# Two projection pieces at a time, with the low part of the kept weights as two 64-row products

## The chip, the cores and the metric

The kernel runs on one NeuronCore of a Trainium2 chip. The metric is the device time of one execution in microseconds. Engines run side by side, each through its own instruction queue in program order, and meet only at semaphores: TensorE (PE, with its weight loads shown as PEld), VectorE (DVE), ScalarE (ACT), GpSimd (POOL), and SyncE (SP), which issues the DMAs.

## What is computed

The input x has 64 batches of 128 x 2048 (channels x time steps, f32). Cut to what matters:

```python
def _L0_cond_ref(x, condition, weights):          # weights (16, 128, 128)
    W = weights[condition]                        # one 128x128 matrix per batch
    return jnp.einsum('bct,bcd->bdt', x, W)       # "projection"

def _L0_ffn_ref(hidden_states, router_weight, router_bias, expert_bias):
    flat = hidden_states.reshape(T, H)            # 64*128 rows of 2048
    logits = jnp.einsum('th,eh->te', flat, router_weight) + router_bias   # 64 experts
    scores = jax.nn.softmax(logits, axis=-1)
    topk_w, topk_idx = jax.lax.top_k(scores, 8)
    w_sum = topk_w.sum(axis=-1, keepdims=True)
    w_dense = zeros.at[rows, topk_idx].add(topk_w)
    bias_mix = jnp.einsum('te,eh->th', w_dense, expert_bias)
    return flat * w_sum + bias_mix

x = x + _L0_ffn_ref(_L0_cond_ref(x, ...), ...)
```

## The kernel before

Products are made exact enough in fp32r by splitting each f32 operand into a high and a low part. Two batches (r = 0, 1) make one item; 32 items go through a pipeline three steps deep, and each step is cut into eight slots v = 0 to 7. A batch's 2048 columns are four pieces of 512. In a step, item i is *new* (its x is transposed in PSUM, split, and multiplied by the router), item i-1 is *mid* (router scores, top 8, softmax, transposed kept weights), and item i-2 is *old* (projection, finish, store). Slot v of the old item is piece n = v % 4 of batch r = v // 4. There are 34 steps, 30 of them with all three kinds of item.

What one slot holds on each engine, in program order (`step` in each engine's block):

- PE: `transposes(v)` (L266, four 128x128 transposes of x into one of four PSUM banks `xt_ps`), then at v = 3 `score` (L302), at v = 7 `turn_kept` (L311), then `project(v)` (L327 to L333), then at v = 1 `turn_z` (L293), and at v = 0, 2, 4, 6 `route` (eight products at L279).
- ACT: `xt_high(v)` (L378, high part of the transposed x), `exponentials` at v = 4, and the high part of x (L386) or of the kept weights (L411) at some slots.
- DVE: `xt_low(v)` (L452, low part of the transposed x), then at v = 7 `kept_low` (L507), at v = 2 `z_sum`, at v = 3 `add_bias` (L465), at v = 5 `keep` (L486, L490), then `finish(v)` (L520), then at v = 3 `top`, at v = 5 `norm` (L498, L502).
- POOL: `x_low` (L601, low part of x) and the choice of the batch's weights.

The projection of a piece is five products of 512 columns into one of two PSUM banks, `p_ps[n % 2]`. Three are for W: high x high, high x low, low x high. Two are for the experts: `expert_hl` holds the experts' high part in rows 0 to 63 and their low part in rows 64 to 127, and `kept_t_hi` and `kept_t_lo` hold the 64 kept weights twice, so that L332 gives kept_hi x (high + low) and L333 gives kept_lo x (high + low). `finish(v)` reads the bank and writes the output tile. A bank may be written again only when the piece before it in that bank is finished, which L321 waits for:

```python
pe.wait_ge(x_lo_ready, PIECES * b + n + 1)
wait(pe, finished, PIECES * b + n - 1)
acc = p_ps[n % 2][:, :]
```

A transpose bank is written again when `xt_low` of four slots before is done (L263). SP loads x eight batches deep and stores each half batch when it is finished.

Of the kernel before, what the change touches and what calls it, by code (L numbers as in the profile page):

```python
# [33 lines left out]
F32 = mybir.dt.float32  # L34
F32R = mybir.dt.float32r
# [5 lines left out]
P = 128  # L41
PIECE = 512
# [5 lines left out]
def adaln_router(nc, x, condition, weights, router_weight, router_bias, expert_bias, out):  # L48
    B, C, T = x.shape
    S, _, D = weights.shape  # L50
    E = router_weight.shape[0]
    PIECES = T // PIECE
# [8 lines left out]
    with ExitStack() as ctx:  # L61
        def sb(name, shape, dt=F32):
            return ctx.enter_context(nc.sbuf_tensor(name, shape, dt))
# [10 lines left out]
        bias_sb = sb("bias_sb", [P, E])  # L74
        router_hl = sb("router_hl", [P, TB, 2, E], F32R)
        expert_hl = sb("expert_hl", [P, T], F32R)
        w_all_hl = sb("w_all_hl", [P, 2, S, D], F32R)

        x_sb = sb("x_sb", [P, XRING, T])
        x_hi = sb("x_hi", [P, 2, T], F32R)  # L80
        x_lo = sb("x_lo", [P, 2, T], F32R)
# [7 lines left out]
        kept_t_hi = sb("kept_t_hi", [P, 2, 2, P], F32R)  # L89
# [83 lines left out]
        def wait(eng, s, value):  # L173

            if is_loop(value) or value > 0:
                eng.wait_ge(s, value)
# [76 lines left out]
        def _(pe):  # L253
# [61 lines left out]
            def project(m, o, v):  # L315


                r, n = v // PIECES, v % PIECES
                b = 8 * m + 2 * o + r
                pe.wait_ge(x_lo_ready, PIECES * b + n + 1)  # L320
                wait(pe, finished, PIECES * b + n - 1)  # L321
                acc = p_ps[n % 2][:, :]
                cols = slice(n * PIECE, (n + 1) * PIECE)
                w = w_hl[:, (2 * o + r) % 8, :, :]
                if n == 0:
                    pe.wait_ge(w_hl_ready, b + 1)
                pe.matmul(acc, w[:, 0, :], x_hi[:, r, cols], start=True, stop=False)  # L327
                pe.matmul(acc, w[:, 0, :], x_lo[:, r, cols], start=False, stop=False)  # L328
                pe.matmul(acc, w[:, 1, :], x_hi[:, r, cols], start=False, stop=False)  # L329
                if v == 0:  # L330
                    pe.wait_ge(kept_t_ready, 4 * m + o + 1)
                pe.matmul(acc, kept_t_hi[:, o % 2, r, :], expert_hl[:, cols], start=False, stop=False)  # L332
                pe.matmul(acc, kept_t_lo[:, o % 2, r, :], expert_hl[:, cols],  # L333
                          start=False, stop=True).then_inc(p_ready, 1)


            pe.wait_ge(ident_ready, 1)
            pe.wait_ge(router_loaded, 16)
# [6 lines left out]
            def step(m, j, new, mid, old):  # L345
                i = UNROLL + j
                for v in range(SLOTS):
                    if new:
                        transposes(m, i, v)
                    if mid and v == 3:  # L350
                        score(m, i - 1)
                    if mid and v == 7:
                        turn_kept(m, i - 1)
                    if old:
                        if i == 2 and v == 0:
                            pe.wait_ge(expert_ready, 1)
                        project(m, i - 2, v)
                    if mid and v == 1:
                        turn_z(m, i - 1)

                    if mid and v == 0:
                        route(m, i - 1, PIECES - 1)
                    if new and v in ((2, 4, 6) if old else (3, 5, 7)):
                        if i == 0 and v == 3:
                            pe.wait_ge(router_ready, 2)
                        route(m, i, v // 2 - 1)
# [5 lines left out]
        def _(act):  # L372
# [46 lines left out]
            def step(m, j, new, mid, old):  # L419
                i = UNROLL + j  # L420
                for v in range(SLOTS):

                    if i == 0 and v == 7:
                        act.wait_ge(w_loaded, 16)
                        act.copy(w_all_hl[:, 0, :, :], w_all).then_inc(w_all_hi_ready, 1)
                    if i == 1 and v == 4:
                        act.wait_ge(expert_loaded, 32)
                        act.copy(expert_hl[:, :], expert_sb).then_inc(expert_hi_ready, 1)
                    if mid and v == 1:
                        zt_copy(m, i - 1)  # L430
                    if new:
                        xt_high(m, i, v)
                    if mid and v == 7:
                        kept_high(m, i - 1)


                    if old and v in (0, 2):
                        x_high(m, i - 2, 1, v // 2)
                    if mid and v in (5, 6):
                        x_high(m, i - 1, 0, v - 5)  # L440
                    if mid and v == 4:
                        exponentials(m, i - 1)
# [5 lines left out]
        def _(dve):  # L448
# [83 lines left out]
            def step(m, j, new, mid, old):  # L532
                i = UNROLL + j
                for v in range(SLOTS):
# [3 lines left out]
                        dve.tensor_tensor(w_all_hl[:, 1, :, :], w_all, w_all_hl[:, 0, :, :].bitcast(F32),  # L538
                                          ALU.subtract).then_inc(w_all_ready, 1)
                    if i == 1 and v == 5:  # L540
                        dve.wait_ge(expert_hi_ready, 1)
                        dve.tensor_tensor(expert_hl[E:2 * E, :], expert_sb[E:2 * E, :],
                                          expert_hl[E:2 * E, :].bitcast(F32),
                                          ALU.subtract).then_inc(expert_ready, 1)
                    if new:
                        xt_low(m, i, v)
# [91 lines left out]
```

## Time and profile before

| | us |
|---|---|
| two executions | 632.86, 633.47 |
| median | 633.16 |
| span of the profiled execution, first to last instruction | 631.5 |
| median less the profiled span | 1.66 |
| PE busy | 588.9 (93%) |
| DVE busy | 508.1 (80%) |
| POOL busy | 377.1 (60%) |
| ACT busy | 340.7 (54%) |

Only one profiled execution is shown, and it has no time of its own beside its span: what lies around the span is taken as the 1.66 us to the median. A PE product is pipelined: its own duration (0.39 us for 512 columns) overlaps the next one's, so its cost on the engine is the distance from its start to the next start. The same goes for DVE and ACT instructions to a smaller degree.

### The profile page before, as it was taken

How to read it: one execution, taken by the hardware profiler on the slowest of the kernel's cores; microseconds unless marked ns; L12 is line 12 of the kernel's file. 1: busy time of each engine (PE TensorE's matmuls, PEld its weight loads, DVE VectorE, ACT ScalarE, POOL GpSimd, SP SyncE). 2: the span in 40 equal slices, each digit the busy share in tenths (PEclk: the TensorE clock that was granted, in tenths of full speed). 3: DMA queues.
4: the chain of work that ended last, by engine and by line, in shares of the span. 5: the costliest groups of instructions: out<-in, count | busy, mean ns of one | idle time of the engine just before them, and what ended most of it. 6: DMA issues, size and time to landing. Idle time of an engine off the chain costs nothing.

```text
span 631.5 us, 12839 instructions
## 1 busy us (share of the span) xinstructions
PE 588.9 (93%) x3600; PEld 502.0 (79%) x3600; DVE 508.1 (80%) x1092; ACT 340.7 (54%) x645; POOL 377.1 (60%) x391
## 2 busy tenths in 40 slices
PE   6679999999999999999999999999999999999977
PEld 5568888888888888888888888888888888888855
DVE  3768878888888888887788888788888788888884
ACT  3735556556555555565555555645655555556531
POOL 0256665665756565656566666566576556565664
PEclk9879999999999999999999999999999999999998
DMA  8905576566567556567556557656656655656334
GB/s 286 343 39 203 204 261 235 200 233 219 210 237 257 194 213 239 201 224 266 206 209 248 191 209 266 228 204 232 214 208 243 247 196 221 234 200 230 133 133 166
DMA packets 28865, 137.07 MB, mean 217 GB/s; under 512 B 3314, under 2 KB 3314, under 8 KB 20722
## 3 DMA queue, kind: packets, MB, share of 16 engines
q1 hardware_dynamic: 28850, 136.88, 59.7%
q8 instruction: 7, 0.11, 0.1%
q14 instruction: 8, 0.07, 0.0%
HBM read 69.76 MB, written 67.11 MB: 217 GB/s over the span
## 4 chain that ended last, share of the span: by engine, by line
POOL 40%; issue 38%; PE 10%; POOLq 7%; DVE 2%; ACT 1%; DMA 1%; ACTq 0%; DVEq 0%
POOL x_lo L601 35%; POOLq L586 6%; POOL w_sb L591 3%; PE zt_ps L279 2%; POOL w_hl L587 2%; PE xt_ps L266 2%; PE p_ps L327 1%; PE p_ps L332 1%; PE p_ps L328 1%; PE p_ps L333 1%; PE p_ps L329 1%; DMA x_sb<-L_ffn_router_weight 1%; DVE kept_twice L498 1%; POOLq L600 0%; POOLq L587 0%
## 5 line engine op out<-in xcount | busy, mean ns | idle before, releaser
L601 POOL TENSOR_TENSOR x_lo<-x_sb,x_hi 128x512 fp32r<-128x512 f32 x256 | 323.0, 1288 | 206.6 <-ACT x_hi L386 206.6
L378 ACT CAST xt_hi<-xt_ps 128x512 fp32r<-128x512 f32 x256 | 150.0, 587 | 198.9 <-PE xt_ps L266 193.0
L452 DVE TENSOR_TENSOR xt_lo<-xt_ps,xt_hi 128x512 fp32r<-128x512 f32 x256 | 174.9, 685 | 95.4 <-ACT xt_hi L378 95.4
L520 DVE SCALAR_TENSOR_TENSOR out_sb<-p_ps,w_sum,x_sb 128x512 f32<-128x512 f32 x256 | 189.5, 740 | 12.2 <-PE p_ps L333 10.4
L266 PE MATMUL xt_ps<-ident,x_sb 128*128 128x128 f32 x1024 | 155.5, 277 | 0.8 <-DMA x_sb<-x 0.8
L327 PE MATMUL p_ps<-x_hi,w_hl 128*128 128x512 f32 x256 | 122.4, 478 | 15.2 <-DVE out_sb L520 13.5
L386 ACT CAST x_hi<-x_sb 128x1024 fp32r<-128x1024 f32 x128 | 134.4, 1052 | 1.6 <-PE p_ps L333 1.6
L266 PEld LDWEIGHTS xt_ps<-ident,x_sb 128*128 128x128 f32 x1024 | 123.9, 143 | 13.5 <-DMA x_sb<-x 1.2
L279 PE MATMUL zt_ps<-xt_hi,router_hl 128*128 128x256 f32 x512 | 129.4, 285 | 0.9 <-DVE xt_lo L452 0.9
L279 PE MATMUL zt_ps<-xt_lo,router_hl 128*128 128x256 f32 x512 | 129.0, 284 | 0.0
L332 PE MATMUL p_ps<-expert_hl,kept_t_hi 128*128 128x512 f32 x256 | 104.3, 407 | 0.0
L279 PEld LDWEIGHTS zt_ps<-xt_hi,router_hl 128*128 128x128 f32 x512 | 97.8, 191 | 6.6 <-DVE xt_lo L452 1.1
L279 PEld LDWEIGHTS zt_ps<-xt_lo,router_hl 128*128 128x128 f32 x512 | 98.0, 191 | 5.1
L329 PE MATMUL p_ps<-x_hi,w_hl 128*128 128x512 f32 x256 | 101.3, 396 | 0.0
L328 PE MATMUL p_ps<-x_lo,w_hl 128*128 128x512 f32 x256 | 100.9, 394 | 0.0
L333 PE MATMUL p_ps<-expert_hl,kept_t_lo 128*128 128x512 f32 x256 | 100.8, 394 | 0.0
L327 PEld LDWEIGHTS p_ps<-x_hi,w_hl 128*128 128x128 f32 x256 | 48.8, 191 | 24.5 <-issue 21.2
L332 PEld LDWEIGHTS p_ps<-expert_hl,kept_t_hi 128*128 128x128 f32 x256 | 48.2, 188 | 19.6 <-DVE kept_t_lo L507 10.0
L498 DVE TENSOR_SCALAR kept_twice<-e_kept,inv_sums 128x128 f32<-128x128 f32 x64 | 60.0, 977 | 0.0
L329 PEld LDWEIGHTS p_ps<-x_hi,w_hl 128*128 128x128 f32 x256 | 48.4, 189 | 11.0
L333 PEld LDWEIGHTS p_ps<-expert_hl,kept_t_lo 128*128 128x128 f32 x256 | 48.3, 189 | 10.1
L328 PEld LDWEIGHTS p_ps<-x_lo,w_hl 128*128 128x128 f32 x256 | 49.4, 193 | 0.2
(40 smaller groups left out, 357.8 us busy)
## 6 DMA issues: line engine op xcount, KB each, us to landing
out<-out_sb SPq DMA_DIRECT2D x128, 512.0 KB, 3.5
x_sb<-x SPq DMA_DIRECT2D x62, 1024.0 KB, 5.7
x_sb<-x SPq DMA_DIRECT2D x4, 512.0 KB, 7.0
out_sb<-L_ffn_expert_bias SPq DMA_DIRECT2D x2, 512.0 KB, 11.7
x_sb<-L_ffn_router_weight SPq DMA_DIRECT2D x1, 512.0 KB, 5.3
bias_sb<-L_ffn_router_bias SPq DMA_DIRECT2D x1, 32.0 KB, 8.8
cond_sb<-itok_B SPq DMA_DIRECT2D x1, 0.2 KB
out_sb<-L_cond_weights SPq DMA_DIRECT2D x1, 0.5 KB, 10.5
```

The source lines that it names most:

```text
L266: last = pe.transpose(xt_ps[v % 4][:, q * P:(q + 1) * P], x_sb[:, (2 * o + r) % XRING, c0:c0 + P], ident[:, :])
L279: last = pe.matmul(zt_ps[:, 0:2 * P], router_hl[:, t, :, :].rearrange("p a e -> p (a e)"), xt[:, n % 2, q, :, :].rearrange("p r c -> p (r ...
L327: pe.matmul(acc, w[:, 0, :], x_hi[:, r, cols], start=True, stop=False)
L328: pe.matmul(acc, w[:, 0, :], x_lo[:, r, cols], start=False, stop=False)
L329: pe.matmul(acc, w[:, 1, :], x_hi[:, r, cols], start=False, stop=False)
L332: pe.matmul(acc, kept_t_hi[:, o % 2, r, :], expert_hl[:, cols], start=False, stop=False)
L333: pe.matmul(acc, kept_t_lo[:, o % 2, r, :], expert_hl[:, cols], start=False, stop=True).then_inc(p_ready, 1)
L378: act.copy(xt_hi[:, n % 2, :, r, :], xt_ps[v % 4][:, :].rearrange("p (q c) -> p q c", c=P)).then_inc(xt_hi_ready, 1)
L386: act.copy(x_hi[:, r, cols], x_sb[:, (2 * o + r) % XRING, cols]).then_inc(x_hi_ready, 1)
L452: dve.tensor_tensor(xt_lo[:, n % 2, :, r, :], xt_ps[v % 4][:, :].rearrange("p (q c) -> p q c", c=P), xt_hi[:, n % 2, :, r, :].bitcast(F32) ...
L520: dve.scalar_tensor_tensor(out_sb[:, r, cols], p_ps[n % 2][:, :], w_sum[:, o % 2, r:r + 1], x_sb[:, (2 * o + r) % XRING, cols], ALU.mult, ...
L601: pool.tensor_tensor(x_lo[:, r, cols], x_sb[:, (2 * o + r) % XRING, cols], x_hi[:, r, cols].bitcast(F32), ALU.subtract).then_inc(x_lo_read ...
```

## The change

`project` is now called at even slots only and takes two pieces, v and v + 1, each in its own bank. For each piece it issues four products: the three for W and kept_hi x (high + low). Then it issues the two products for kept_lo, one per piece. They use 64 rows: rows 0 to 63 of `kept_t_lo` for the first piece and rows 64 to 127 for the second, against a new tile `expert_hh` that holds the experts' high part in both halves. The term kept_lo x low is no longer computed. The order of the calls in ACT's and DVE's steps is untouched, and so is the place of `transposes` and `route` in PE's.

```diff
@@ tiles
         expert_hl = sb("expert_hl", [P, T], F32R)
+        expert_hh = sb("expert_hh", [P, T], F32R)
@@ project
-                pe.wait_ge(x_lo_ready, PIECES * b + n + 1)
-                wait(pe, finished, PIECES * b + n - 1)
-                acc = p_ps[n % 2][:, :]
-                cols = slice(n * PIECE, (n + 1) * PIECE)
                 w = w_hl[:, (2 * o + r) % 8, :, :]
                 if n == 0:
                     pe.wait_ge(w_hl_ready, b + 1)
-                pe.matmul(acc, w[:, 0, :], x_hi[:, r, cols], start=True, stop=False)
-                pe.matmul(acc, w[:, 0, :], x_lo[:, r, cols], start=False, stop=False)
-                pe.matmul(acc, w[:, 1, :], x_hi[:, r, cols], start=False, stop=False)
-                if v == 0:
-                    pe.wait_ge(kept_t_ready, 4 * m + o + 1)
-                pe.matmul(acc, kept_t_hi[:, o % 2, r, :], expert_hl[:, cols], start=False, stop=False)
-                pe.matmul(acc, kept_t_lo[:, o % 2, r, :], expert_hl[:, cols],
-                          start=False, stop=True).then_inc(p_ready, 1)
-
+                for k in range(2):
+                    pe.wait_ge(x_lo_ready, PIECES * b + n + k + 1)
+                    wait(pe, finished, PIECES * b + n + k - 1)
+                    acc = p_ps[k][:, :]
+                    cols = slice((n + k) * PIECE, (n + k + 1) * PIECE)
+                    pe.matmul(acc, w[:, 0, :], x_hi[:, r, cols], start=True, stop=False)
+                    pe.matmul(acc, w[:, 0, :], x_lo[:, r, cols], start=False, stop=False)
+                    pe.matmul(acc, w[:, 1, :], x_hi[:, r, cols], start=False, stop=False)
+                    if v == 0 and k == 0:
+                        pe.wait_ge(kept_t_ready, 4 * m + o + 1)
+                    pe.matmul(acc, kept_t_hi[:, o % 2, r, :], expert_hl[:, cols], start=False, stop=False)
+                for k in range(2):
+                    rows = slice(k * E, (k + 1) * E)
+                    cols = slice((n + k) * PIECE, (n + k + 1) * PIECE)
+                    pe.matmul(p_ps[k][:, :], kept_t_lo[rows, o % 2, r, :], expert_hh[rows, cols],
+                              start=False, stop=True).then_inc(p_ready, 1)
@@ step of PE
-                    if old:
+                    if old and v % 2 == 0:
@@ step of ACT
-                        act.copy(expert_hl[:, :], expert_sb).then_inc(expert_hi_ready, 1)
+                        act.copy(expert_hh[:, :], expert_sb).then_inc(expert_hi_ready, 1)
+                        act.copy(expert_hl[0:E, :], expert_sb[0:E, :]).then_inc(expert_hi_ready, 1)
@@ step of DVE
-                        dve.wait_ge(expert_hi_ready, 1)
+                        dve.wait_ge(expert_hi_ready, 2)
                         dve.tensor_tensor(expert_hl[E:2 * E, :], expert_sb[E:2 * E, :],
-                                          expert_hl[E:2 * E, :].bitcast(F32),
+                                          expert_hh[E:2 * E, :].bitcast(F32),
                                           ALU.subtract).then_inc(expert_ready, 1)
```

PE before, in a full step from the transposes of slot 3 to those of slot 4 (`xt_ps` is the transposes' bank, `p_ps` the projection's):

```order
L266 MATMUL xt_ps<-ident,x_sb 128x128 x3
L299 ISA
L302 MATMUL scores_ps<-z_sb,w_sb 128x64 [waits z_ready,w_ready]
L302 MATMUL scores_ps<-z_sb,w_sb 128x64
L320 REGISTER_ALU
L327 MATMUL p_ps<-x_hi,w_hl 128x512 [waits finished,x_lo_ready]
L328 MATMUL p_ps<-x_lo,w_hl 128x512
L329 MATMUL p_ps<-x_hi,w_hl 128x512
L332 MATMUL p_ps<-expert_hl,kept_t_hi 128x512
L333 MATMUL p_ps<-expert_hl,kept_t_lo 128x512
L176 REGISTER_ALU
L266 MATMUL xt_ps<-ident,x_sb 128x128 [waits xt_lo_ready]
```

Here the transposes of slot 3 stand ahead of the projection of slot 3, and the projection of slot 3 stands between the transposes of slots 3 and 4.

PE now, the projection's second piece of a pair (slot 3 of the pair 2, 3), then the first row of `route`:

```order
L334 MATMUL p_ps<-expert_hl,kept_t_hi 128x512
L325 REGISTER_ALU
L329 MATMUL p_ps<-x_hi,w_hl 128x512 [waits finished,x_lo_ready]
L330 MATMUL p_ps<-x_lo,w_hl 128x512
L331 MATMUL p_ps<-x_hi,w_hl 128x512
L334 MATMUL p_ps<-expert_hl,kept_t_hi 128x512
L338 MATMUL p_ps<-expert_hh,kept_t_lo 128x512 x2
L276 REGISTER_ALU
```

The second piece has a wait for `finished` of its own, and both 64-row products stand behind it.

PE now, from the end of that `route` to the transposes of slot 4:

```order
L280 MATMUL zt_ps<-xt_lo,router_hl 128x256
L267 MATMUL xt_ps<-ident,x_sb 128x128 [waits xt_lo_ready]
L267 MATMUL xt_ps<-ident,x_sb 128x128 x3
L300 ISA
L303 MATMUL scores_ps<-z_sb,w_sb 128x64 [waits z_ready,w_ready]
L303 MATMUL scores_ps<-z_sb,w_sb 128x64
L177 REGISTER_ALU
L267 MATMUL xt_ps<-ident,x_sb 128x128 [waits xt_lo_ready]
```

The transposes of slot 3 now stand behind the projection of slots 2 and 3 and behind `route`, and no projection stands between them and those of slot 4.

DVE now, slots 2 and 3 of a step (the same rows in the same order as before):

```order
L457 TENSOR_TENSOR xt_lo<-xt_ps,xt_hi 128x4x128 [waits xt_hi_ready]
L463 TENSOR_REDUCE z_sb<-scores_ps 128x128 [waits z_in_ps]
L525 SCALAR_TENSOR_TENSOR out_sb<-p_ps,w_sum,x_sb 128x512 [waits p_ready]
L457 TENSOR_TENSOR xt_lo<-xt_ps,xt_hi 128x4x128 [waits xt_hi_ready]
L470 TENSOR_TENSOR logits<-scores_ps,bias_sb 128x128 [waits exp_ready,logits_in_ps]
L525 SCALAR_TENSOR_TENSOR out_sb<-p_ps,w_sum,x_sb 128x512 [waits p_ready,logits_ready]
```

`finish` of slot 3 (the last row) stands behind `xt_low` of slot 3 (the fourth).

## Rows read from the trace of the kernel before

**Rows 1.** The page's head: span, busy time and share of each engine, instructions.

```profile
span 631.5 us, 12839 instructions
PE 588.9 (93%) x3600; PEld 502.0 (79%) x3600; DVE 508.1 (80%) x1092; ACT 340.7 (54%) x645; POOL 377.1 (60%) x391
```

**Rows 2.** A stretch of one step: start and end, length, busy us (instructions) per engine, granted clock, DMA.

```profile
300.34:319.10 18.76, 18.10 (x113) 15.47 (x112) 15.59 (x35) 10.49 (x20) 11.75 (x13) 1.00 0.62 224
```

**Rows 3.** Waits of the whole span: engine, instruction, what ended the wait; total us, times, longest.

```profile
PE p_ps L327 <- DVE out_sb L520: 13.5, 28, 0.5
PE scores_ps L311 <- DVE kept_twice L498: 13.3, 32, 5.5
```

**Rows 4.** PE in order of time, slots 0 and 1 of a step: start, duration, instruction.

```profile
301.42 0.49 PE L327 MATMUL p_ps<-x_hi,w_hl 128*128 128x512 f32 x1 [0.48 <-DVE out_sb L520]
...
302.85 0.28 PE L279 MATMUL zt_ps<-xt_hi,router_hl 128*128 128x256 f32 x1
...
303.81 0.60 PE L266 MATMUL xt_ps<-ident,x_sb 128*128 128x128 f32 x4
304.16 0.48 PE L327 MATMUL p_ps<-x_hi,w_hl 128*128 128x512 f32 x1
304.48 0.39 PE L328 MATMUL p_ps<-x_lo,w_hl 128*128 128x512 f32 x1
...
305.17 0.40 PE L333 MATMUL p_ps<-expert_hl,kept_t_lo 128*128 128x512 f32 x1
```

**Rows 5.** ACT in order of time, the high part that follows those transposes.

```profile
304.44 0.59 ACT L378 CAST xt_hi<-xt_ps 128x512 fp32r<-128x512 f32 x1
```

**Rows 6.** DVE in order of time, parts of one step.

```profile
300.55 0.73 DVE L520 SCALAR_TENSOR_TENSOR out_sb<-p_ps,w_sum,x_sb 128x512 f32<-128x512 f32 x1
...
305.06 0.69 DVE L452 TENSOR_TENSOR xt_lo<-xt_ps,xt_hi 128x512 fp32r<-128x512 f32 x1 [0.93 <-ACT xt_hi L378]
305.67 0.74 DVE L520 SCALAR_TENSOR_TENSOR out_sb<-p_ps,w_sum,x_sb 128x512 f32<-128x512 f32 x1
...
310.02 0.28 DVE L465 TENSOR_TENSOR logits<-scores_ps,bias_sb 128x128 f32<-128x128 f32 x1
310.43 0.75 DVE L520 SCALAR_TENSOR_TENSOR out_sb<-p_ps,w_sum,x_sb 128x512 f32<-128x512 f32 x1
...
314.61 0.22 DVE L486 SCALAR_TENSOR_TENSOR e_kept<-e_all,e_rest 128x64 f32<-128x64 f32 x1
...
315.13 0.75 DVE L520 SCALAR_TENSOR_TENSOR out_sb<-p_ps,w_sum,x_sb 128x512 f32<-128x512 f32 x1
...
319.97 0.68 DVE L452 TENSOR_TENSOR xt_lo<-xt_ps,xt_hi 128x512 fp32r<-128x512 f32 x1
...
320.90 0.73 DVE L520 SCALAR_TENSOR_TENSOR out_sb<-p_ps,w_sum,x_sb 128x512 f32<-128x512 f32 x1
```

**Rows 7.** PE in order of time, the last steps, which have no transposes.

```profile
614.76 0.44 PE L311 MATMUL scores_ps<-ident,kept_twice 128*128 128x128 f32 x2 [2.41 <-DVE kept_twice L498]
...
617.64 0.63 PE L329 MATMUL p_ps<-x_hi,w_hl 128*128 128x512 f32 x1
618.07 0.63 PE L332 MATMUL p_ps<-expert_hl,kept_t_hi 128*128 128x512 f32 x1
...
626.04 0.39 PE L333 MATMUL p_ps<-expert_hl,kept_t_lo 128*128 128x512 f32 x1
```

**Rows 8.** DVE in order of time, the finish after that last product.

```profile
626.46 0.75 DVE L520 SCALAR_TENSOR_TENSOR out_sb<-p_ps,w_sum,x_sb 128x512 f32<-128x512 f32 x1 [0.46 <-PE p_ps L333]
```

**Rows 9.** PE in order of time, the start: the only 64-row products, then 128-row ones.

```profile
6.20 1.94 PE L341 MATMUL p_ps<-ident,x_sb 64*128 64x64 f32 x16 [6.20 <-DMA x_sb<-L_ffn_router_weight]
8.06 3.67 PE L266 MATMUL xt_ps<-ident,x_sb 128*128 128x128 f32 x16
...
18.88 0.39 PE L279 MATMUL zt_ps<-xt_hi,router_hl 128*128 128x256 f32 x1 [0.87 <-DVE xt_lo L452]
```

**Rows 10.** PE by stretches: length, PE busy (instructions), granted clock, DMA.

```profile
617.00:620.00 3.00, 3.00 (x9) 0.57 0.43 175
```

**Rows 11.** Groups by line and shape: count, busy us, mean ns, idle before and its releaser.

```profile
L428 ACT CAST expert_hl<-out_sb 128x2048 fp32r<-128x2048 f32 x1 | 1.9, 1899 | 2.8 <-DMA out_sb<-L_ffn_expert_bias 2.8
```

## The prediction

> **What bounds the kernel now.** I began with the page's head: PE is busy 93% of the span, DVE 80%, POOL 60%, ACT 54% [rows 1]. That says PE is the engine to look at, but a busy average does not say what ends a step. The table of stretches gives the length of a full step, 18.76 us, at the full granted clock, 2.4 GHz [rows 2]. The list of waits shows how little PE waits: the projection waits for `finish` 28 times for 13.5 us in all, and `turn_kept` waits for `norm` 32 times, once for 5.5 us in the start-up [rows 3]. So a step is PE's own instruction stream with about 1.3 us of waits in it. By starts in PE's timeline: the transposes of a slot 0.35 us (303.81 to 304.16), a product of 512 columns 0.23 (304.48 to 305.17 is three), the first product behind transposes 0.32 (304.16 to 304.48), a `route` of eight products 0.96 (302.85 to 303.81) [rows 4]. The chain of waits is no help here; it follows POOL, which is mostly idle.
>
> The second thing to read is the loop between PE, ACT and DVE, because its order is fixed on each engine. From the start of transposes to `xt_high` it is 0.63 us (303.81 to 304.44), to `xt_low` 0.62 more (305.06), to `finish` 0.61 more (305.67) [rows 4 to 6]. From the start of a `finish` to the product that waited for it, it is 0.87 us (300.55 to 301.42) [rows 4, 6]. Before the change this loop is slack in most slots: `finish(v)` follows `xt_low(v)`, whose transposes PE issues ahead of projection v, and the same bank is wanted again only two slots later.
>
> **The change part by part.**
>
> 1. Products on PE. Four pairs per step each lose two products of 0.23 us and gain two 64-row ones. Call the time of these two together Q. Also, per pair, one switch from transposes to projection is gone (0.09 us). Alone this is a gain of 4 x (0.46 + 0.09 - Q) = 2.2 - 4Q us a step.
>
> 2. The order. This is the part that decides. `transposes(v+1)` for even v now stands behind projection v and v+1 and behind `route`. DVE's order is unchanged: `finish(v+1)` still stands behind `xt_low(v+1)`, which needs those transposes. And projection v+3, the second piece of the next pair, uses the bank of v+1 and waits for `finish(v+1)`. So piece v+3 cannot start until this has run after piece v+1: its four products, Q, `route`, transposes, `xt_high`, `xt_low`, `finish`. One turn of the loop is 0.87 + (4 x 0.23 + 0.09 restart) + Q + 0.96 + 0.63 + 0.62 + 0.61 = 4.70 + Q. The restart of 0.09 is taken from the product behind transposes; the nearest bounds are 0 and that value.
>
> 3. What DVE does inside the loop between `xt_low` and `finish`. At v = 3 `add_bias` adds 0.41 (310.02 to 310.43). At v = 5 `keep` adds 0.52 (314.61 to 315.13). At v = 7 the turn goes through DVE alone: from `finish(5)` over `norm`, `xt_low(6)` and `finish(6)` to `xt_low(7)` is 4.84 us (315.13 to 319.97), and over `kept_low` to `finish(7)` 0.93 more (to 320.90) [rows 6]. The way over PE from `finish(5)` to `xt_low(7)` is 0.87 + 1.01 + Q + 0.96 + 0.63 + 0.62 = 4.09 + Q, less than 4.84 as long as Q is under 0.75; so there Q costs nothing. Most of the 4.84 is `norm`. Its three instructions stand behind slot 5 on DVE as before, and nothing that they wait for moves, so I leave their time as it is.
>
> 4. The step: slot 7's turn 4.84 + 0.93, then 0.87 to piece 1, 1.01, Q, 0.96, 1.86 to `finish(1)`, = 10.47 + Q; to `finish(3)` 4.70 + 0.41 + Q = 5.11 + Q; to `finish(5)` 4.70 + 0.52 + Q = 5.22 + Q. Sum 20.80 + 3Q.
>
> 5. Q. No row shows 64-row products side by side. From below: one product's time, 0.23, if both run at once and entering and leaving costs nothing. From above: two in turn, 0.46, and twice the part of a product that normally overlaps the next, 0.39 - 0.23 = 0.16: 0.78 [rows 4]. The nearest row is the start, where sixteen 64-row transposes are followed by 128-row ones: sixteen in 1.94 us, the last lasting 0.31, makes 0.11 apiece; the first 128-row one starts 0.23 after the last, 0.12 more than the pitch [rows 9]. That is one switch, in a stretch that ran at about half speed: those 128-row transposes come 0.21 us apart (3.67 less 0.47 over fifteen) against 0.09 (0.35 over four) in a full step. Two such switches at 0.12 give 0.23 + 0.24 = 0.47; with half of that at full clock, 0.35. I take **0.41**. So the step is 22.03 us, 3.27 more than 18.76, and 30 full steps give **+98 us**.
>
> The Trainium skill, "TensorEngine Tiling (Array Packing)", Key Properties, says that changing the tiling mode drains TensorE. By that rule with the row's price unhalved Q would be 0.47 and the sum 3 x 30 x 0.06 = 5 us more; the 0.12 in the row agrees that something is paid. The skill's "TensorE: Matmul & The Clock Gate", Part 3, says products on different row groups start about 4 ns apart; by that, and with no price for a switch, Q would be 0.23 and the sum 16 us less. No row here shows either at the full clock.
>
> 6. The last two steps have no transposes. There a pair waits for `finish` only: 0.42 from the last product's start to `finish` (626.04 to 626.46), 0.87 to release, 1.01, 0.92 for the second piece, and Q - 0.23: 3.40 per pair [rows 7, 8]. Before, two pieces take ten products, 2.3 us. Four pairs of the last step cost +4.4; the step before it has `route`, `score` and the wait of 2.41 between them, so I take half: +2.2. Together **+6.6 us**.
>
> 7. The extra copy of the experts' high part on ACT is one instruction in the start-up, while PE waits 5.5 us for `kept_twice` [rows 3]. It stands ahead of `exponentials` there, so it may show. Below: nothing, if other start-up waits cover it. Above: one copy like the one beside it, which has a group of its own [rows 11], 1.9 us. I take 1. The waits of `turn_kept` for `norm` and of the projection for `x_low` are not on the way: PE reaches both later than before, since it lost time ahead of them. SP's loads and stores follow `finish`, and get more time per byte in a longer step.
>
> Sum: 631.5 + 98 + 6.6 + 1 = 737 of span; with 1.66 around it 739. The median of the runs is 633.16, which is that same 1.66 above the span. I say **738**.
>
> **Rivals.**
>
> - *The loop does not bind* (I misread who stands behind whom, or the wait for `finished` is met some other way). It decides if DVE is through with `finish(v+1)` before PE, which needs about 3.7 + Q us of its own from piece v+1 to piece v+3, gets there. Then PE's stream decides: 2.2 - 4 x 0.41 = 0.6 us saved a step, up to 1.3 with Q = 0.23, and 0.4 for the `turn_kept` wait that goes: -18 to -50 us, 583 to 615. For it: PE is 93% busy. Against it: the order rows leave no other way, and the loop's 4.70 + Q is a full microsecond longer than 3.7 + Q in rows that I have little room to misread. Chance 4%.
> - *The loop binds only in part*, as DVE catches up over the two transposes in a row, and the savings cancel it: within 2%, 620 to 646. Chance 2%.
> - *The two products do not overlap*, Q = 0.78. Slot 7's turn is then just on the PE way. Step 23.14 + 0.03, +132, tail +9.5, extra copy 1: 776. This is in the forecast's own cases, at its end; chance 14%.
> - *The clock falls.* Piece 7 waits about 1.5 us in each step (the turn to it is 5.22 + Q, and PE's own work in it is 1.01 + Q + 0.96 + two transposes of 0.35 + 1.01 = 3.68 + Q); pieces 3 and 5 wait up to 1.0. A gap of 2.41 us was followed by some 3 us at 1.2 GHz (products 0.43 apart, 617.64 to 618.07, granted 0.57 in that stretch), and a gap of 0.87 was not [rows 7, 9, 10]. 1.5 lies between. Once a step, seven products at 0.43 in place of 0.23 are 1.4 us: +42 on top, 780. Chance 9%.
>
> **Numbers.** The forecast (loop binds, full clock, Q from 0.23 to about 0.6) has 71%, with 721 at Q = 0.23 (20.80 + 0.69 = 21.49, +82, tail +6), 710 if also the restart costs nothing, and 757 at Q = 0.6. Adding most of the overlap rival's side up to 768 brings the range **712 to 768** to about 8 in 10; out of it are the clock, the top of the overlap case, and the two below. About 2% is what a measurement of this kernel can tell from no change. Faster by more than that 4%, within 2%, slower 94%.
>
> **What would show it.** Right: a step of about 22 us; idle time before L329 that DVE's L525 ends, four or five times a step, over 3 us in all; DVE idle before `xt_low` ended by ACT, and before `finish` ended by PE; PE share down to 80% or less. The distance from the first L338 to the first `route` product is Q, and shows if the two run together. Wrong: second pieces that start 0.23 us behind the first piece's last product; a clock row below 9 in the middle; or a wait that ends with `x_low`, which I have put off the path.

## The result

| | before | after |
|---|---|---|
| median of two executions, us | 633.16 | 755.34 (754.80, 755.88) |
| profiled span, us | 631.5 | 752.8 |
| a full step (mean), us | 18.76 | 22.62 |

The change makes the kernel 1.193 times as long, interval 1.190 to 1.195. The forecast of slower holds, and 755 lies in the range of 712 to 768; the 738 is 17 us short.

The span grew by 121.3 us. From the first transposes of the first full step to `turn_kept` of the last one it was 561.25 us (37.87 to 599.12) and is 677.56 (39.68 to 717.24): **+116.3** belong to the full steps. What lies ahead of them grew by 1.8, and the rest, from that `turn_kept` to the end, by 3.2.

### The profile page after: what moved, and what is told of

The parts are those of the page before. It is cut to its first block, busy times and chain, and to the rows that moved or that the text cites. A ratio compares the mean times of both kernels' runs of the same rounds, so it can differ in the third digit from the quotient of the medians.

```text
span 752.8 us, 12840 instructions
## 1 busy us (share of the span) xinstructions
PE 636.0 (84%) x3600; PEld 464.7 (62%) x3600; DVE 511.6 (68%) x1092; ACT 333.4 (44%) x646; POOL 375.8 (50%) x391
## 4 chain that ended last, share of the span: by engine, by line
PE 41%; DVE 30%; issue 17%; ACT 8%; DMA 2%; SPq 1%; DVEq 1%; ACTq 0%
PE zt_ps L280 14%; DVE out_sb L525 13%; DVE kept_twice L503 8%; ACT xt_hi L382 7%; PE p_ps L329 6%; PE p_ps L338 6%; PE xt_ps L267 6%; DVE xt_lo L457 4%; PE p_ps L331 3%; PE p_ps L330 3%; PE p_ps L334 3%; DVE e_kept L491 2%; DMA out_sb<-L_ffn_expert_bias 2%; DVE logits L470 1%; SPq L209 1%
## 5 line engine op out<-in xcount | busy, mean ns | idle before, releaser
L329 PE MATMUL p_ps<-x_hi,w_hl 128*128 128x512 f32 x256 | 121.1, 473 | 91.0 <-DVE out_sb L525 91.0
L267 PE MATMUL xt_ps<-ident,x_sb 128*128 128x128 f32 x1024 | 151.0, 277 | 0.2 <-DMA x_sb<-x 0.2
L280 PE MATMUL zt_ps<-xt_hi,router_hl 128*128 128x256 f32 x512 | 142.2, 310 | 1.5 <-DVE xt_lo L457 1.5
L329 PEld LDWEIGHTS p_ps<-x_hi,w_hl 128*128 128x128 f32 x256 | 48.1, 188 | 145.6 <-issue 130.1
L267 PEld LDWEIGHTS xt_ps<-ident,x_sb 128*128 128x128 f32 x1024 | 121.2, 145 | 0.5 <-DMA x_sb<-x 0.4
L334 PE MATMUL p_ps<-expert_hl,kept_t_hi 128*128 128x512 f32 x256 | 103.6, 405 | 0.0
L338 PE MATMUL p_ps<-expert_hh,kept_t_lo 64*128 64x512 f32 x256 | 64.0, 496 | 0.0
L334 PEld LDWEIGHTS p_ps<-expert_hl,kept_t_hi 128*128 128x128 f32 x256 | 48.0, 188 | 21.4 <-DVE kept_t_lo L512 11.8
L395 ACT COPY zt_sb<-zt_ps 128x256 f32<-128x256 f32 x32 | 11.9, 372 | 95.3 <-PE zt_ps L280 95.3
L338 PEld LDWEIGHTS p_ps<-expert_hh,kept_t_lo 64*128 64x128 f32 x256 | 23.8, 183 | 46.1 <-issue 46.1
```

The costliest lines, as they stand in the source:

```text
L267: last = pe.transpose(xt_ps[v % 4][:, q * P:(q + 1) * P], x_sb[:, (2 * o + r) % XRING, c0:c0 + P], ident[:, :])
L280: last = pe.matmul(zt_ps[:, 0:2 * P], router_hl[:, t, :, :].rearrange("p a e -> p (a e)"), xt[:, n % 2, q, :, :].rearrange("p r c -> p (r ...
L338: pe.matmul(p_ps[k][:, :], kept_t_lo[rows, o % 2, r, :], expert_hh[rows, cols], start=False, stop=True).then_inc(p_ready, 1)
```

## The profile after

The page's head, to be held against [rows 1]:

```profile
span 752.8 us, 12840 instructions
PE 636.0 (84%) x3600; PEld 464.7 (62%) x3600; DVE 511.6 (68%) x1092; ACT 333.4 (44%) x646; POOL 375.8 (50%) x391
```

DVE's and POOL's busy times hardly move (508.1 and 377.1 before). PE's rises by 47.1 us with the same number of instructions: a product's end counts as busy where the next one does not overlap it, which is so ahead of a wait and around the 64-row products. The other 74 us of the growth are idle time of PE. One step by stretches, the columns as in [rows 2]:

```profile
380.69:403.38 22.69, 19.70 (x113) 14.30 (x113) 15.77 (x35) 10.17 (x20) 11.72 (x13) 1.00 0.51 185
```

The same 113 products, at the same full clock, in 22.69 us instead of 18.76. The waits of the whole span, to be held against [rows 3]:

```profile
DVE xt_lo L457 <- ACT xt_hi L382: 138.8, 99, 2.7
...
PE p_ps L329 <- DVE out_sb L525: 91.0, 156, 1.5
DVE out_sb L525 <- PE p_ps L338: 84.9, 97, 2.1
```

PE waits for `finish` 156 times where it did 28 times, and DVE in its turn waits for ACT and for PE. Three engines that wait for one another is how a loop looks in a list of waits. It can be followed in order of time. The number in brackets behind a row is how long the engine stood idle just before it, and which instruction ended that. PE in the changed kernel, from a pair to the transposes behind it, and the second pieces of three pairs:

```profile
381.45 0.40 PE L334 MATMUL p_ps<-expert_hl,kept_t_hi 128*128 128x512 f32 x1
381.78 0.49 PE L338 MATMUL p_ps<-expert_hh,kept_t_lo 64*128 64x512 f32 x2
382.21 0.39 PE L280 MATMUL zt_ps<-xt_hi,router_hl 128*128 128x256 f32 x1
382.43 0.28 PE L280 MATMUL zt_ps<-xt_lo,router_hl 128*128 128x256 f32 x1
382.55 0.28 PE L280 MATMUL zt_ps<-xt_hi,router_hl 128*128 128x256 f32 x1
...
383.27 0.60 PE L267 MATMUL xt_ps<-ident,x_sb 128*128 128x128 f32 x4
...
386.02 0.47 PE L329 MATMUL p_ps<-x_hi,w_hl 128*128 128x512 f32 x1 [0.26 <-DVE out_sb L525]
...
388.60 0.60 PE L267 MATMUL xt_ps<-ident,x_sb 128*128 128x128 f32 x4
...
391.77 0.47 PE L329 MATMUL p_ps<-x_hi,w_hl 128*128 128x512 f32 x1 [0.81 <-DVE out_sb L525]
...
397.62 0.47 PE L329 MATMUL p_ps<-x_hi,w_hl 128*128 128x512 f32 x1 [1.32 <-DVE out_sb L525]
```

ACT in the same step:

```profile
389.23 0.59 ACT L382 CAST xt_hi<-xt_ps 128x512 fp32r<-128x512 f32 x1 [2.84 <-PE xt_ps L267]
```

DVE in the same step:

```profile
387.64 0.75 DVE L525 SCALAR_TENSOR_TENSOR out_sb<-p_ps,w_sum,x_sb 128x512 f32<-128x512 f32 x1 [0.84 <-PE p_ps L338]
389.85 0.69 DVE L457 TENSOR_TENSOR xt_lo<-xt_ps,xt_hi 128x512 fp32r<-128x512 f32 x1 [1.46 <-ACT xt_hi L382]
390.46 0.28 DVE L470 TENSOR_TENSOR logits<-scores_ps,bias_sb 128x128 f32<-128x128 f32 x1
390.87 0.75 DVE L525 SCALAR_TENSOR_TENSOR out_sb<-p_ps,w_sum,x_sb 128x512 f32<-128x512 f32 x1
...
396.72 0.75 DVE L525 SCALAR_TENSOR_TENSOR out_sb<-p_ps,w_sum,x_sb 128x512 f32<-128x512 f32 x1
...
399.12 1.26 DVE L507 TENSOR_TENSOR w_sum<-sums,inv_sums 128x2 f32<-128x2 f32 x1
...
401.57 0.67 DVE L457 TENSOR_TENSOR xt_lo<-xt_ps,xt_hi 128x512 fp32r<-128x512 f32 x1
...
402.50 0.73 DVE L525 SCALAR_TENSOR_TENSOR out_sb<-p_ps,w_sum,x_sb 128x512 f32<-128x512 f32 x1
```

Follow one turn. The transposes of slot 3 start at 388.60, `xt_high` 0.63 later, `xt_low` 0.62 later (389.85); `add_bias` at 390.46, `finish(3)` at 390.87, and the piece that waited for it (L329) 0.90 later, at 391.77. It is the second piece of the pair 4, 5, which is the first to use the bank of piece 3 again. Behind it stand its own products, the pair of 64-row ones, `route` and the next transposes. Every link is within 0.03 us of what rows 4 to 6 gave.

**Q can be read too.** The product after L334 at 381.45 would have started at 381.68. The pair starts at 381.78, the first `route` product at 382.21, and the second `route` product 0.22 behind it where 0.12 is usual. From L334 to the transposes it is 1.82 us; with no 64-row products it would be 0.23 + 0.96 = 1.19. So **Q = 0.63**: 0.10 to enter, 0.43 from the pair's start to the next product, 0.10 that the first product after it is late for the next. The two 64-row products last 0.49 together, which is the time of one (0.50 in a kernel further down that issues them singly): they do run side by side. What was to be gained there was lost around it.

## The experiments

Two theories were put to the chip. **Order**: the loop from `transposes(v+1)` over `finish(v+1)` to piece v+3 sets the step. **Mode**: the 64-row products themselves cost the time, and the order is harmless. They predict different things for each part alone. Each ratio below is to the kernel before, run on the same chip (633.2 to 633.5 us).

### Order without 64-row products

```diff
-                    pe.matmul(p_ps[k][:, :], kept_t_lo[rows, o % 2, r, :], expert_hh[rows, cols],
+                    pe.matmul(p_ps[k][:, :], kept_t_lo[:, o % 2, r, :], expert_hl[:, cols],
```

> The change with its two 64-row products per pair replaced by two 128-row ones (kept_t_lo x expert_hl, as before the change). Order theory (the loop over transposes, xt_low and finish costs the time): the loop stays; only Q goes from the 0.63 us measured in the changed kernel to 0.46, in three of the four turns, 0.5 us a step: about 739, and the idle time ahead of L329 stays at 90 us or more. Rival, mode theory (the 64-row products and their switches cost the time): back to 633 or below. A third: the products run at no price and the pair saves PE time, then this is slower than 755.

Measured: 741.4 us, ratio 1.169 (1.165 to 1.173), step 22.15; by the loop's sum with Q = 0.46 it is 22.18. PE waits for `finish` 155 times, 94.6 us. The full-row products are 14 us **faster** than the 64-row pair, and 108 of the 122 us remain without any 64-row product. Mode falls as the main cause.

### 64-row products without the order

The kernel before, its one low product per piece cut to 64 rows, the halves taken in turn (the experts' low part is left out of that product, as in the change).

```diff
+                rows = slice((n % 2) * E, (n % 2 + 1) * E)
-                pe.matmul(acc, kept_t_lo[:, o % 2, r, :], expert_hl[:, cols],
+                pe.matmul(acc, kept_t_lo[rows, o % 2, r, :], expert_hh[rows, cols],
```

> The order of before (one piece at a time, transposes of each slot ahead of its projection), but the kept_lo product of each piece is one 64-row product against expert_hh (rows 0 to 63 for even pieces, 64 to 127 for odd ones), the experts' low part left out of it. So each piece pays entering and leaving the 64-row products and nothing runs side by side. From the changed kernel: entering costs 0.10 us, the drain behind the last product 0.20, the first product after it 0.10: 0.40 a visit, eight visits a step, of which a third hides in waits: a step of 20.6 to 21.5 us, 695 to 720. Rival, that the 0.40 comes from two products in different row groups together, not from 64 rows as such: 633.

Measured: 695.3 us, ratio 1.097 (1.095 to 1.100), step 20.62. PE in order of time in this kernel:

```profile
302.14 0.40 PE L330 MATMUL p_ps<-x_hi,w_hl 128*128 128x512 f32 x1
302.38 0.39 PE L333 MATMUL p_ps<-expert_hl,kept_t_hi 128*128 128x512 f32 x1
302.69 0.50 PE L335 MATMUL p_ps<-expert_hh,kept_t_lo 64*128 64x512 f32 x1
303.13 0.66 PE L267 MATMUL xt_ps<-ident,x_sb 128*128 128x128 f32 x4
```

From L333 to the 64-row product it is 0.31 in place of 0.23, and from there to the next instruction 0.44: 0.75 from L333 to the transposes where two full products take 0.46, and from the transposes to the next product 0.41 where it was 0.35 [rows 4]. A visit to 64 rows thus costs 0.35 us more than the full product it replaces. Eight of them are 2.8 us a step; 1.86 show. The rest went into waits that the step had before: its products and transposes alone, by starts, leave about 1.3 us of its 18.76 to waits, while here PE is busy in all 20.62 us of a step (303.13 to 323.75) and no longer waits for `finish` at all, for which it waited 28 times before. So the price is real and is paid per visit: the change makes four visits a step, and three of them lie on the loop.

### Both 64-row products on the same rows

`kept_t_lo[0:E]` and `expert_hh[0:E]` for both pieces: the second piece's part takes the wrong rows, the work is of the same size.

> The change with both 64-row products of a pair on rows 0 to 63, so that they cannot run side by side if that needs different rows. If the two overlapped in the changed kernel: Q goes from 0.63 to 0.86, three to four turns a step, 0.7 to 0.9 us a step, 776 to 783, and the second L338 starts 0.23 behind the first. If they were never side by side: 755.

Measured: 789.2 us, ratio 1.247 (1.245 to 1.249). PE in this kernel:

```profile
301.81 0.39 PE L334 MATMUL p_ps<-expert_hl,kept_t_hi 128*128 128x512 f32 x1
302.13 0.73 PE L338 MATMUL p_ps<-expert_hh,kept_t_lo 64*128 64x512 f32 x2
302.79 0.39 PE L280 MATMUL zt_ps<-xt_hi,router_hl 128*128 128x256 f32 x1
```

0.73 for the two against 0.49 in the change, and 0.66 to the next product against 0.43: on the same rows they go one after the other, on different rows together. The rival Q = 0.78 of the prediction was this case, and the change isn't it. Most steps take 23.4 to 23.5 us (20.80 + 3 x 0.86 = 23.38), but in about a quarter of them, 24.4 to 24.8, a fall of the clock adds 1 us (granted 0.93 over such a step, and `route` products that come 0.21 apart in place of 0.12); that is why it came out above the expected time.

### DVE's order changed: finish ahead of xt_low

In full steps `finish(v)` of odd v stands ahead of `xt_low(v)`, which takes the transposes out of the loop; at slot 3 `add_bias` follows `finish`, and `xt_low(3)` follows that.

```diff
-                    if new:
+                    early = new and old and v % 2 == 1
+                    if early:
+                        finish(m, i - 2, v)
+                    if new and not (early and v == 3):
                         xt_low(m, i, v)
...
-                        finish(m, i - 2, v)
+                        if not early:
+                            finish(m, i - 2, v)
```

> The change with DVE's order altered alone: in full steps finish of an odd slot stands ahead of xt_low of that slot, so that it no longer waits for transposes that PE issues behind the pair. 64-row products stay. Order theory: the loop is cut, a step falls from 22.7 to about 20.6 us (what is left is norm and the late transposes), some 690 to 700. Mode theory: nothing is gained, 755.

Measured: 734.5 us, ratio 1.159 (1.155 to 1.162). The link is real, since cutting it gives 21 us back, and PE's waits for `finish` fall from 156 to 36. But the expectation is missed by some 40 us: the waits were not gone, they were gathered in one place, and behind that place the clock falls in many steps. The profiled execution took 780.2 us at a mean granted clock of 0.88, the other four 733.3 to 735.4 at 0.96, so it shows more of the clock than they lost. PE in this kernel:

```profile
396.74 0.50 PE L329 MATMUL p_ps<-x_hi,w_hl 128*128 128x512 f32 x1 [1.55 <-DVE out_sb L525]
...
398.32 0.80 PE L334 MATMUL p_ps<-expert_hl,kept_t_hi 128*128 128x512 f32 x1 [0.61 <-DVE kept_t_lo L512]
...
399.34 0.63 PE L330 MATMUL p_ps<-x_lo,w_hl 128*128 128x512 f32 x1
399.77 0.63 PE L331 MATMUL p_ps<-x_hi,w_hl 128*128 128x512 f32 x1
400.20 0.63 PE L334 MATMUL p_ps<-expert_hl,kept_t_hi 128*128 128x512 f32 x1
400.75 0.79 PE L338 MATMUL p_ps<-expert_hh,kept_t_lo 64*128 64x512 f32 x2
401.48 0.58 PE L280 MATMUL zt_ps<-xt_hi,router_hl 128*128 128x256 f32 x1
401.86 0.41 PE L280 MATMUL zt_ps<-xt_lo,router_hl 128*128 128x256 f32 x1
...
610.49 0.50 PE L329 MATMUL p_ps<-x_hi,w_hl 128*128 128x512 f32 x1 [1.54 <-DVE out_sb L525]
```

The stretch around the first of these waits, columns as in [rows 10]:

```profile
396.00:404.00 8.00, 6.65 (x22) 4.79 (x22) 4.28 (x8) 1.20 (x2) 3.14 (x3) 0.62 0.56 197
```

Piece 0 now waits 1.55 us for `finish(6)`, which stands behind `norm`, then 0.61 us for `kept_low`, and after that the products come 0.43 us apart: 1.2 GHz. Behind the same two waits in another step of the same execution (1.54 at 610.49, then 0.62) the clock stayed at 1.00, and the step took 21.28 us. The prediction's clock rival exists, then, but in this kernel and not in the change.

The miss has two halves. A step in which the clock stays takes 21.28 us where 20.6 was expected: 0.7 x 30 = 20 us with no help of the clock. The last full steps of the profile alternate between 21.28 at full clock and 22.76 at 0.93, on average 22.0, and that is also what 734.5 us leaves for a step (22.62 less 20.8 / 30 is 21.93). So, as an estimate, the clock makes the other half, some 20 us.

### PE's order changed: both transposes ahead of the pair

```diff
+                    if ahead and v % 2 == 0:
+                        transposes(m, i, v)
+                        transposes(m, i, v + 1)
```

`score` then goes behind the pair 2, 3 and `turn_kept` behind the last `route`.

> The change with PE's order altered alone: in full steps the transposes of both slots of a pair stand ahead of the pair, score behind the pair of slots 2 and 3, turn_kept behind the last route. 64-row products stay. Order theory: the loop is cut on the other side, a step of about 20.0 us, some 675. Mode theory: 755 or more.

Measured: 712.4 us, ratio 1.124 (1.120 to 1.127). Right in direction (43 us back of 122), too good by 37 us in size. The groups of DVE's instructions in this kernel (count, then busy us and mean ns) name the larger part of what ate the rest:

```profile
L499 DVE SCALAR_TENSOR_TENSOR e_kept<-e_all,e_rest 128x64 f32<-128x64 f32 x64 | 70.3, 1133 | 0.0
...
L515 DVE TENSOR_TENSOR w_sum<-sums,inv_sums 128x2 f32<-128x2 f32 x32 | 5.8, 181 | 0.0
```

`keep` takes 1133 ns an instruction; in the kernel before it takes 241. `w_sum` takes 181 where it took 1224. POOL, then DVE, then PE in one step of this kernel:

```profile
394.43 5.00 POOL L614 TENSOR_TENSOR x_lo<-x_sb,x_hi 128x512 fp32r<-128x512 f32 x4 [1.96 <-ACT x_hi L398]
```

```profile
394.86 0.94 DVE L499 SCALAR_TENSOR_TENSOR e_kept<-e_all,e_rest 128x64 f32<-128x64 f32 x1
...
395.73 1.31 DVE L499 SCALAR_TENSOR_TENSOR e_kept<-e_all,e_rest 128x64 f32<-128x64 f32 x1
...
397.17 0.72 DVE L533 SCALAR_TENSOR_TENSOR out_sb<-p_ps,w_sum,x_sb 128x512 f32<-128x512 f32 x1
```

```profile
398.04 0.47 PE L329 MATMUL p_ps<-x_hi,w_hl 128*128 128x512 f32 x1 [1.61 <-DVE out_sb L533]
```

In the kernel before, `x_low` runs from 315.00 to 320.01 of a step, `keep` at 314.61 just ahead of it, and `norm` with `w_sum` from 315.79 to 318.79 beside it. Here `keep` lies beside it and `w_sum` behind it. In both the slow instructions are those beside POOL's `x_low`, four instructions of 1.25 us, and a small DVE instruction there takes about as long as one of POOL's. Moving the order moved which instruction it hit, and that one stands on the path: `finish(5)` (397.17) stands behind `keep`, and piece 7 waits 1.61 us for it. From `keep` to `finish(5)` it is 2.31 us where it was 0.52, and `w_sum` gives 1.1 of that back later. I had kept DVE's durations as they were. The clock takes a smaller part, which I had not priced either: five of the full steps in this profile take 22.4 us at a granted clock of 0.92, the others 20.9 at 1.00, so some 7 of the 37 us are the clock's. The others are still 0.9 us above the expected 20.0; how much of that is `keep` alone was not tested.

### The same with full rows

The previous kernel, with 128-row low products.

> As the run before it (transposes of both slots ahead of the pair), with 128-row products in place of the 64-row ones. Order theory with Q = 0.46 instead of 0.63: 0.5 us less a step, about 660; so 64 rows lose against 128 rows here too. If the 64-row pair saves PE time wherever the loop does not hide it, this is slower than the run before it by up to 0.23 x 4 x 30 = 28 us.

Measured: 692.3 us, ratio 1.093 (1.089 to 1.097): 20 us less than with 64 rows, where four Q per step at 0.63 - 0.46 make 0.17 x 4 x 30 = 20. The agreement is a little better than it should be: between steps at full clock the difference is 20.91 - 20.34 = 0.57 us in place of 0.68, and the rest is that three steps lost the clock here where five did. The price of the 64-row pair is confirmed a second time in the main; the expected 660 is missed with the same long `keep` (here 1200 ns). Even so repaired, pairing loses.

### What the low product is worth at all

The kernel before with the kept_lo product left out (that term is missing).

```diff
-                pe.matmul(acc, kept_t_hi[:, o % 2, r, :], expert_hl[:, cols], start=False, stop=False)
-                pe.matmul(acc, kept_t_lo[:, o % 2, r, :], expert_hl[:, cols],
+                pe.matmul(acc, kept_t_hi[:, o % 2, r, :], expert_hl[:, cols],
                           start=False, stop=True).then_inc(p_ready, 1)
```

> The kernel before without the product kept_t_lo x expert_hl (its term is left out): what a product of 512 columns is worth at most in the old order, with no switch and no new loop. PE bound: 8 x 0.23 = 1.84 us less a step; with norm's lump on DVE in the way 1.2 us, 597. If PE does not bind: 633. This is twice what the pair of 64-row products could have saved.

Measured: 596.9 us, ratio 0.943 (0.941 to 0.944), step 17.60. Eight products of 0.23 are 1.84 us a step, and 1.16 of it arrives; the rest turns into waits: `turn_kept` waits 27.8 us for `norm` in place of 13.3, the projection 20.1 us for `finish` in place of 13.5. So with everything else as it was, 36 us is all that any treatment of this product could have saved.

### The wait that is left before: w_sum later

`w_sum` (L502) takes 1224 ns beside `x_low`, at the head of slot 5's chain, and is first needed by `finish` of the next item. It is moved behind `kept_low` in slot 7. Nothing is left out.

```diff
+            def sum_kept(m, o):
+                i = 4 * m + o
                 wait(dve, finished, SLOTS * (i - 1))
...
                         kept_low(m, i - 1)
+                        sum_kept(m, i - 1)
```

> The kernel before with one instruction of norm moved on DVE: w_sum's product (1.2 us beside POOL's x_low) goes from slot 5 to slot 7, behind kept_low, where POOL rests. Nothing left out. If norm's lump sets the wait of piece 0 (0.7 us a step) and of the kept weights, a step is 0.7 to 0.9 us shorter, 606 to 613. If PE's stream alone bounds: 633.

Measured: **605.6 us, ratio 0.957 (0.955 to 0.958)**. A step of this kernel by stretches, and its group of `w_sum`:

```profile
304.92:322.77 17.85, 17.68 (x113) 15.50 (x113) 14.65 (x35) 10.47 (x21) 11.76 (x13) 1.00 0.63 235
```

```profile
L504 DVE TENSOR_TENSOR w_sum<-sums,inv_sums 128x2 f32<-128x2 f32 x32 | 11.0, 343 | 0.0
```

0.9 us off a step by a reordering of one DVE instruction of 128x2 elements, and PE is busy 17.68 of 17.85 us. This beats the kernel before and the changed one, and computes all the terms.

### The same move in the changed kernel

> The changed kernel with the same edit as in the kernel before: w_sum's product goes from slot 5 to slot 7 on DVE, behind kept_low. There it gave 0.90 us a step. Order theory: in the changed kernel the turn of slot 7 has a second way over PE of 4.09 + 0.63 = 4.72 us beside DVE's 4.84, so at most 0.12 is gained and 0.25 is added ahead of finish(7): no gain, 753 to 761. Rival, that norm on DVE is what the changed kernel waits for: 1 us a step less, 725.

Measured: 755.9 us, ratio 1.194 (1.191 to 1.196): no change against 755.3, though DVE's busy time fell from 511.6 to 481.1 us. Slot 7's turn has the way over PE right behind the one through DVE (4.09 + 0.63 = 4.72 against 4.84). Two rows of DVE in this kernel:

```profile
418.82 0.72 DVE L527 SCALAR_TENSOR_TENSOR out_sb<-p_ps,w_sum,x_sb 128x512 f32<-128x512 f32 x1
...
423.51 0.69 DVE L457 TENSOR_TENSOR xt_lo<-xt_ps,xt_hi 128x512 fp32r<-128x512 f32 x1 [0.96 <-ACT xt_hi L382]
```

From `finish(5)` to `xt_low(7)` it is 4.69 us, and now 0.96 of that is idle. What gives 28 us in one order gives nothing in the other: that is the loop's signature, since only links on the loop count.

### And in the repaired one

The kernel with both transposes ahead and full rows, with `w_sum` moved.

> Two pieces at a time with 128-row products, transposes of both slots ahead of the pair, and w_sum's product late: everything that the runs so far point to, in the paired form. A step of 19.5 to 20.4 us, 665 to 692: still above the kernel before (633) and far above the unpaired one with the late sum (606), because the projection of a pair still holds back finish of its first piece. If pairing as such costs nothing once the loop and the 64 rows are gone: 606 or below.

Measured: 693.2 us, ratio 1.093 (1.090 to 1.095), against 692.3 without the move: nothing, just above what was expected. There `keep`, not `w_sum`, lies beside `x_low`. What sets the step of that kernel was not taken apart.

## Why the prediction was right, and where its size was off

- **The loop (steps 2 and 3): right.** Shown by the links in the trace, by full rows (step 22.15 against 22.18), and by the two repairs, each of which moves the time by cutting one link (21 and 43 us back; both gave back less than I expected, as told there). The four turns sum to 20.80 + 3 x 0.63 = 22.69, measured 22.62.
- **Slot 7's turn: right**, to go through DVE at 4.84 (396.72 to 401.57 is 4.85) and not over PE. That Q costs nothing there held by 0.12 us.
- **Step 5, Q = 0.41: the term that was mis-sized.** It is 0.63. 3 x 0.22 x 30 = 20 us, the whole miss of 17 and a little more. The concurrency was taken rightly, at 0.23; what goes with it was taken as 0.18 and is 0.40. The row it came from [rows 9] held one exit behind small transposes, in a stretch at half the pace of a full step, and I halved its 0.12. That was too much: in the kernel with DVE's order changed, a visit at 1.2 GHz costs 0.12 to enter (400.20 to 400.75, less 0.43), 0.30 behind (400.75 to 401.48, less 0.43) and 0.17 between the next two products (0.38 less 0.21), 0.59 in all against 0.40 at full clock, so there the price at full clock is a third less and not half. The larger part of the miss is that the row's one exit was small (0.12 against 0.20 at full clock), and that it showed neither an entry, 0.10, nor a late second product, 0.10. Nor was the half pace of that stretch the granted clock, which is 1.00 from 8 to 12 us. The unhalved price, Q = 0.47, would have been nearer, and still too low. The Trainium skill, "TensorEngine Tiling (Array Packing)", Key Properties, has the rule that changing the mode drains TensorE; the trace agrees and sets the price at 0.40 us a visit.
- **Step 1's reading "alone a gain of 2.2 - 4Q": wrong sign of the product part.** With 0.63 for two 64-row products and 0.46 for two full ones, the saving it counted on is a loss of 0.17 a pair.
- **Step 4, the full steps: +98 forecast, +116 measured**, by Q: with 0.63 in it the sum gives 22.69 a step, 0.07 above the mean measured.
- **Step 6, the last two steps: +6.6 forecast, +3.2 measured.** From `turn_kept` of the last step to the end it is 749.65 - 733.25 = 16.40 after and 628.38 - 614.76 = 13.62 before, +2.8 in place of +4.4; the pairs there start 3.4 to 3.6 us apart, as forecast (3.40), but I left out that before lost some 1.4 us there to the clock (products 0.43 apart [rows 7]) and that the change doesn't. The step ahead of it grew by 0.4, not 2.2.
- **Step 7, the extra copy: 1 forecast, 1.8 measured.** ACT in the changed kernel:

```profile
27.14 1.90 ACT L433 CAST expert_hl<-out_sb 64x2048 fp32r<-64x2048 f32 x1
```

It takes as long with 64 rows as with 128 [rows 11], nothing covers it, and PE's first `turn_kept` starts 1.81 us later (37.49 for 35.68). The upper bound was right. The three parts make 121.3 us of span against 105.6 forecast; the other 1.6 of the 17 are the median, which lies 2.5 above the profiled span and not 1.66, and my rounding of 739 to 738.
- **The clock rival: wrong for this change.** A gap of 1.26 to 1.32 us stands in each full step ahead of piece 7 (the forecast's 1.5 by starts), and the granted clock of every full step is 1.00. It came true in other kernels: in many steps with DVE's order changed, in about a quarter of them with both products on the same rows, behind gaps no longer than here, and in five with both transposes ahead.
- **The overlap rival: wrong**, as the run with both products on the same rows shows. Its tail of +9.5 was a slip: by step 6's own terms it is 6.6 + 6 x 0.37 = 8.8.
- **What would show it:** the length of the step and the waits' releasers as announced, with five waits for `finish` in a full step, but 2.8 us in all and not over 3. PE's share did not fall to 80% but to 84%; I had not thought of the ends of pipelined products that nothing overlaps.

## What to carry to other kernels

Before two pieces of work are put together, write down for each bank or buffer which instruction frees it and what that instruction stands behind on its own engine: batching on one engine moves the release behind work that it had nothing to do with, and here the loop's length, not the number of products, set the step. Price an edit of half-height products by the visit and not by the rows. And look at small instructions with long durations: a 128x2 operation that takes 1.2 us can be moved for less effort than any product can be saved.

## What the runs showed of the hardware

- Two 64-row products of 512 columns on different rows start together (0.49 us for both; 0.73 on the same rows), as the Trainium skill says in "TensorE: Matmul & The Clock Gate", Part 3. A visit costs 0.40 us beyond one product: 0.10 ahead of it, 0.20 behind, and 0.10 between the first two 128-row products after it; at 1.2 GHz it was 0.59. For one pair per visit, 0.63 against 0.46, it lost in both orders tried (755.3 against 741.4 us, 712.4 against 692.3); whether more pairs per visit would pay was not tried.
- Small DVE instructions beside POOL's `x_low` last 0.9 to 1.3 us where the same ones elsewhere last 0.15 to 0.22 (means of the groups: `keep` 1133 against 241 ns, `w_sum` 1224 against 181), while `xt_low` and `finish`, which read PSUM, keep their 0.7. That it goes with the place in the order, both ways, is shown; the mechanism itself was not isolated. The Trainium skill, "SBUF — State Buffer", Who interferes with whom, says that a DVE instruction with two SBUF inputs, or in a two-port mode, and a GpSimd one that reads SBUF shut each other out for a whole instruction. The runs agree: `keep` and `w_sum` have two SBUF inputs and last about one `x_low` of 1.25 us there, and `finish` and `xt_low` have one input in PSUM.
- The length of a gap on PE did not tell whether the clock fell behind it. In the changed kernel a gap of 1.26 to 1.32 us stands in each full step, and the granted clock is 1.00 in all of them; with both products on the same rows the same gap was followed by 1.2 GHz in about a quarter of the steps. With both transposes ahead a gap of 1.6 to 2.0 us stands in each full step, and five of them lost the clock (granted 0.92 over the step). With DVE's order changed, gaps of 1.55 and 0.61 us were followed by 1.2 GHz, while 1.54 and 0.62 in another step were not. What does tell them apart stays open.
